# Ten of twenty gathers moved behind the first layer's first result, in a recommendation tower on eight cores

## The chip, the cores and the metric

One Trainium2 chip, all eight cores, one program. Each core computes 64 of the 512 rows; the cores do not speak with each other. The time is device microseconds of the slowest core, the median of several executions. Cores 0 to 3 are one die, cores 4 to 7 the other.

## What is computed

For each of 512 samples, 39 embedding rows of 16 numbers are looked up in 39 tables. Two layers of pairwise products follow, then a small perceptron:

```python
e = jnp.stack([tbl_m[ids[:, m]] for m in range(39)], axis=1)      # 512, 39, 16
x1 = relu(einsum('bhd,bmd,shm->bsd', e,  e, W1) + b1)             # 512, 128, 16
x2 = relu(einsum('bhd,bmd,shm->bsd', x1, e, W2) + b2)
z = concatenate([x1.sum(-1), x2.sum(-1), dense_ctx], axis=-1)     # 512, 272
h = relu(z @ W_top1 + b_top1); h = relu(h @ W_top2 + b_top2); y = h @ W_top3
```

## The kernel before, in words

A core's 64 samples are cut into three parts of 16, 16 and 32 (`E`, L37). A column is one number of the 16 of one sample, so a core has 1024 columns: 256, 256 and 512 in the three parts, eight tiles of 128 in all.

**Gathers.** All 39 tables stand in one HBM tensor. GpSimd adds the table starts to the ids (L305) and issues 20 indirect DMAs (L307 to L312), each of 128 rows of 64 bytes: 5 for part 0, 5 for part 1, 10 for part 2 (`FH`). Each part has its semaphore, `gathered[c]`. GpSimd's later work is additions: ScalarE scales a matmul bank into one of six `scaled` buffers (L521) and GpSimd adds it to `part` (L322), 31 of them, with two folds at the end of each pair (L328, L331).

**From gather to layer 1.** For part c, VectorE spreads the gathered rows (`set_apart`, L354, two instructions), TensorE turns them with 32 small instructions (`turn`, L560), ScalarE writes the high half of the turned values (`x_high_part`, L496) and VectorE the low half (L362). TensorE then repeats rows by selection matrices (`repeat`, L575): first one factor, which ScalarE copies (L500), then seven others, which VectorE multiplies with the first (`product`, L372). TensorE contracts the seven products with W1 (`layer1`, L585), VectorE adds the bias and clips to x1 (L378, semaphore `x1_ready`), ScalarE and VectorE split it into high and low (L508, L383). `scalars` (L595) and `copy_scalars` (L504) bring x0 to columns.

**Layer 2.** Eight tiles in four pairs; for each pair ten groups of four fields, for each group two halves (one tile each): 80 banks, three matmuls a bank (L625, L626, L629). Group numbers run on over the pairs: `at = pair * 10 + g`. Half of the banks are read by VectorE, which multiplies and adds each field into `acc` (L404), half by ScalarE, which scales for GpSimd. Pair 0 is part 0, pair 1 is part 1, pairs 2 and 3 are part 2. The banks rotate over five of the eight PSUM banks, over six once `at` is past `X1_AT[LAST]` (L245). Pooled sums of x1 (L389), the end of a pair's x2 (L412 to L426), TensorE's pooling of x2 (L638) and the perceptron (L703, L711, L716) complete it.

**The order written by hand.** Part 0's layer 1 runs alone. The steps of parts 1 and 2 are strewn behind the groups of layer 2, each engine's `layer1_behind(at)`: `TURN_AT` is the group behind which part 2 is turned (VectorE's spreading stands one group earlier, L431), `FIRST_AT` the group of the first factor, `SECOND_AT` that of the first product, and x1 is finished at `X1_AT = SECOND_AT + 6 + 1` (L100). Each engine runs its queue in order. A pair's first matmuls wait for x1's high half of their part (L611), the third of them for the low half (L628). VectorE also takes the weights' low halves of groups 3 to 9 between the banks of pair 0 (L345).

**SyncE's queue.** It loads ids, three pieces of W2, then waits for part 0's gathers and loads seven more (L286) and the biases; it waits for all gathers of part 2 (L289) and then issues six loads for the perceptron.

Of the kernel before, what the change touches and what calls it, by code (L numbers as in the profile page):

```python
# [37 lines left out]
CHUNKS = len(E)  # L38
LAST = CHUNKS - 1
MP = 40  # L40
F = [P // e for e in E]
FH = [MP // f for f in F]
EX = [slice(sum(E[:c]), sum(E[:c + 1])) for c in range(CHUNKS)]
ROWS = [sum(FH[:c]) for c in range(CHUNKS + 1)]
# [48 lines left out]

TURN_AT = (None, -1, 3)
FIRST_AT = (None, 0, 8)
SECOND_AT = (None, 1, 9)  
LAG = (None, 1, 1)
X1_AT = tuple(at if at is None else at + L1_TILES - 1 + lag for at, lag in zip(SECOND_AT, LAG))  # L100
WARM = (0, 0, 0)
# [3 lines left out]
def fields(g):  # L105
    return range(MG * g, min(MG * (g + 1), M))


def build(nc, args, out):
# [4 lines left out]
    with ExitStack() as ctx:  # L114
        def sb(name, shape, dt=F32):
            return ctx.enter_context(nc.sbuf_tensor(name, shape, dt))

        def sem(name):
            return ctx.enter_context(nc.semaphore(name))
# [22 lines left out]
        rows_sb = sb("rows_sb", [P, ROWS[-1]], I32)  # L142
        emb = sb("emb", [P, ROWS[-1], D])
# [43 lines left out]
        gathered = [sem(f"gathered{c}") for c in range(CHUNKS)]  # L187
# [15 lines left out]
        x1_ready = sem("x1_ready")  # L203
# [23 lines left out]
        def act_scaled(bank):  # L227

            return ACT_ORDER.index(bank) + 1
# [5 lines left out]
        def pool_added(bank):  # L235

            return POOL_ORDER.index(bank) + 1

        def last_of(order, pair):
            return [bank for bank in order if bank[0] == pair][-1]  # L240
# [39 lines left out]
        @block.sync  # L280
        def _(sp):
            sp.dma_start(ids_sb[:], ids.rearrange("p (k n) -> p k n", k=2)).then_inc(ids_in, 16)
            for n in range(GROUPS):
                if n == EARLY:
                    sp.wait_ge(gathered[0], 16 * FH[0])
                sp.dma_start(w2_raw[:, pieces(n)], w2[:, pieces(n)]).then_inc(w2_in[n], 16)  # L286
            sp.dma_start(b1_sb[:], b1).then_inc(small_in, 16)
            sp.dma_start(b2_rep[:], bass.AP(b2.tensor, 0, [[0, P], [1, S]])).then_inc(small_in, 16)
            sp.wait_ge(gathered[LAST], 16 * FH[LAST])  # L289
            sp.dma_start(dense_sb[:], dense_t).then_inc(mlp_in, 16)  # L290
            sp.dma_start(wt1_z_sb[:], wt1_z.rearrange("(k p) n -> p k n", p=P)).then_inc(mlp_in, 16)
            sp.dma_start(wt1_d_sb[:], wt1_d).then_inc(mlp_in, 16)
            sp.dma_start(wt2_sb[:], wt2.rearrange("(k p) n -> p k n", p=P)).then_inc(mlp_in, 16)
            sp.dma_start(bt2_sb[:], bass.AP(bt2.tensor, 0, [[1, P], [P, O2]]), allow_slow_non_contiguous=True).then_inc(mlp_in, 16)
            sp.dma_start(wt3_sb[:], bass.AP(wt3.tensor, 0, [[1, P], [P, O2]]), allow_slow_non_contiguous=True).then_inc(mlp_in, 16)

            sp.wait_ge(y_ready, 1)
            sp.dma_start(out.rearrange("b o -> o b"), y_sb[:]).then_inc(y_out, 16)
            sp.wait_ge(y_out, 16)

        @block.gpsimd
        def _(pool):

            pool.wait_ge(ids_in, 16)
            nc.gpsimd.tensor_tensor(rows_sb[:], ids_sb[:, 0, :], ids_sb[:, 1, :], ALU.add).then_inc(rows_ready, 1)  # L305
            pool.wait_ge(rows_ready, 1)
            for c in range(CHUNKS):  # L307
                for n in range(ROWS[c], ROWS[c + 1]):
                    nc.gpsimd.indirect_dma_start(  # L309
                        out=emb[:, n, :], out_offset=None, in_=tables,  # L310
                        in_offset=bass.IndirectOffsetOnAxis(ap=rows_sb[:, n:n + 1], axis=0)
                    ).then_inc(gathered[c], 16)  # L312


            for pair in range(PAIRS):
                for bank in [bank for bank in POOL_ORDER if bank[0] == pair]:
                    _, g, half = bank
                    t, n, width = 2 * pair + half, pool_added(bank), len(fields(g)) * S
                    pool.wait_ge(scaled_ready, act_scaled(bank))
                    if n > 1:  # L320
                        pool.wait_ge(part_added, n - 1)
                    nc.gpsimd.tensor_tensor(part[:, t, 0:width], part[:, t, 0:width],  # L322
                                            scaled[:, (n - 1) % SCALED_RING, 0:width], ALU.add).then_inc(part_added, 1)
                if pair == PAIRS - 1:
                    break
                tiles = slice(2 * pair, 2 * pair + 2)
                pool.wait_ge(part_added, pool_added(last_of(POOL_ORDER, pair)))
                nc.gpsimd.tensor_tensor(part[:, tiles, 0:2 * S], part[:, tiles, 0:2 * S], part[:, tiles, 2 * S:4 * S],  # L328
                                        ALU.add).then_inc(part_folded, 1)
                pool.wait_ge(part_folded, 2 * pair + 1)  # L330
                nc.gpsimd.tensor_tensor(part[:, tiles, 0:S], part[:, tiles, 0:S], part[:, tiles, S:2 * S],  # L331
                                        ALU.add).then_inc(part_folded, 1)

        @block.vector
        def _(dve):
# [12 lines left out]
            def set_apart(c):  # L348
                dve.wait_ge(fold_in, 16)
                dve.wait_ge(gathered[c], 16 * FH[c])  # L350
                shape = [P, F[c], FH[c], D // APART]
                for part_d in range(APART):
                    ds = slice(part_d * D // APART, (part_d + 1) * D // APART)
                    nc.vector.tensor_tensor(  # L354
                        emb_apart[:, c, :, ds].rearrange("p (f j) d -> p f j d", f=F[c]),
                        emb[:, None, ROWS[c]:ROWS[c + 1], ds].to_broadcast(shape),
                        fold_sb[:, MASK[E[c]]].rearrange("p (f j d) -> p f j d", j=1, d=1).to_broadcast(shape),
                        ALU.mult).then_inc(apart_ready, 1)

            def x_low_part(c):  # L360
                dve.wait_ge(x_high_ready, c + 1)
                nc.vector.tensor_tensor(x_split[X_LOW:X_ROWS, COLS[c]], turned(c), x_split[0:MP, COLS[c]].bitcast(F32),  # L362
                                        ALU.subtract).then_inc(x_low_ready, 1)

            def product(c, j):
                n, rep = c * L1_TILES + j, c * REPS + 1 + j
                dve.wait_ge(first_ready, c + 1)
                dve.wait_ge(rep_made, rep + 1)
                factor = rep_bank_of(c, 1 + j)
                if n >= PROD_RING:  # L370
                    dve.wait_ge(prod_used, n - PROD_RING + 1)
                nc.vector.tensor_tensor(prod[:, n % PROD_RING, 0:WIDTH[c]], first[:, COLS[c]], factor, ALU.mult  # L372
                                        ).then_inc(prod_ready, 1)
# [54 lines left out]
            def layer1_behind(at):  # L428

                for c in range(1, CHUNKS):  # L430
                    if c > 1 and at == TURN_AT[c] - 1:  # L431
                        set_apart(c)
                    if c > 1 and at == TURN_AT[c]:
                        x_low_part(c)
                    if 0 <= at - SECOND_AT[c] < L1_TILES:
                        product(c, at - SECOND_AT[c])
                    if at == X1_AT[c]:
# [45 lines left out]
        def _(act):  # L483
# [9 lines left out]
            def x_high_part(c):  # L493
                act.wait_ge(x_cleared, 1)
                act.wait_ge(x_turned, c + 1)
                nc.scalar.copy(x_split[0:MP, COLS[c]], turned(c)).then_inc(x_high_ready, 1)  # L496

            def first_factor(c):
                act.wait_ge(rep_made, c * REPS + 1)
                nc.scalar.copy(first[:, COLS[c]], rep_bank_of(c, 0)).then_inc(first_ready, 1)  # L500
# [23 lines left out]
            def layer1_behind(at):  # L524
                for c in range(1, CHUNKS):
                    if c > 1 and at == TURN_AT[c]:
                        x_high_part(c)
                    if at == FIRST_AT[c]:
                        first_factor(c)
# [22 lines left out]
        def _(pe):  # L552
# [103 lines left out]
            def layer1_behind(at):  # L656
                for c in range(1, CHUNKS):
                    if at == TURN_AT[c]:
                        turn(c)
                    if at == FIRST_AT[c]:  # L660
                        repeat(c, 0)
                        scalars(c)
                    j = at - SECOND_AT[c]
                    if 0 <= j - LAG[c] < L1_TILES:
# [134 lines left out]
```

## Time and profile before

| | us |
|---|---|
| median of three runs (lowest, highest) | 139.56 (139.33, 141.2) |
| the profiled execution | 139.68 |
| its span on core 1, the longest | 136.5 |
| spans of cores 0 to 3 | 132.6, 136.5, 131.7, 136.2 |
| spans of cores 4 to 7 | 118.4, 118.5, 121.0, 118.0 |

A span goes from a core's first instruction to its last; the execution's own time also holds what lies around it. Engines in the rows: PE is TensorE's matmuls, PEld its weight loads, DVE VectorE, ACT ScalarE, POOL GpSimd, SP SyncE; a q behind a name is the engine's own queue, here its DMA issues. A row of a stretch gives its window and length, then the busy time (and the count) of PE, PEld, DVE, ACT and POOL, TensorE's granted clock, the busy share of the DMA engines and GB/s.

### The profile page before, as it was taken

The numbers are of one execution on the slowest core, as the hardware profiler recorded it, in microseconds if no ns is written. First come the engines' busy times: TensorE is split into PE (matmuls) and PEld (weight loads), VectorE is DVE, ScalarE is ACT, GpSimd is POOL, SyncE is SP. The second block draws the span as 40 slices with busy tenths as digits, with TensorE's granted clock in tenths as the row PEclk, the third lists the DMA queues.
The fourth block names the chain that finished last, engine by engine and source line by source line (L and its number), as shares of the span: only waits on it lengthen the run. The fifth ranks groups of instructions, "written<-read, shape, count | busy, mean of one in ns | idle before, by whom it ended". The sixth has DMA issues, their size and how long they took to land.

```text
span 136.2 us, 1619 instructions; the slowest of 8 cores (118.0 to 136.5 us)
## 1 busy us (share of the span) xinstructions
PE 95.1 (70%) x470; PEld 74.6 (55%) x470; DVE 84.1 (62%) x231; ACT 53.5 (39%) x176; POOL 66.2 (49%) x62
## 2 busy tenths in 40 slices
PE   0000510000399996997999999999998999998784
PEld 0000500000278964875685766778876887886682
DVE  2105500000245489999989887859999979989211
ACT  2113000000390276064365363367886786870000
POOL 0378777780000003425648144737977797994000
PEclk9999999999999999999999999999999999999755
DMA  3981796101810000000000000000000000000000
GB/s 107 240 247 30 192 245 122 7 7 14 286 23 0 0 5 2 0 2 0 0 0 5 0 0 0 0 0 0 5 5 0 0 0 2 0 0 0 0 0 0
DMA packets 4423, 5.26 MB, mean 39 GB/s; under 512 B 1564, under 2 KB 2652, under 8 KB 4415
## 3 DMA queue, kind: packets, MB, share of 16 engines
q1 hardware_dynamic: 3254, 3.73, 10.2%
q10 hardware_dynamic: 521, 1.28, 3.3%
q0 software_dynamic: 640, 0.17, 1.8%
q8 instruction: 3, 0.05, 0.2%
q14 instruction: 5, 0.04, 0.1%
HBM read 5.17 MB, written 0.00 MB: 38 GB/s over the span
## 4 chain that ended last, share of the span: by engine, by line
PE 52%; another core or an unknown queue 16%; DVE 14%; DMA 7%; issue 6%; ACT 2%; SPq 1%; DVEq 0%; ACTq 0%
PE banks L585 11%; PE banks L625 10%; PE banks L629 10%; PE banks L626 10%; DMA w_raw<-in_w 7%; DVE acc L404 6%; PE banks L560 3%; PE banks L575 3%; PE banks L711 3%; DVE prod L372 2%; DVE w_low L345 2%; PE banks L703 1%; DVE x L423 1%; PE banks L638 1%
## 5 line engine op out<-in xcount | busy, mean ns | idle before, releaser
L322 POOL TENSOR_TENSOR part<-part,scaled 128x512 f32<-128x512 f32 (+1 forms) x31 | 39.9, 1286 | 47.1 <-ACT scaled L521 45.4
L521 ACT ACTIVATE scaled<-banks,x 128x128 f32<-128x128 f32 x121 | 34.0, 374 | 22.1 <-PE banks L629 22.0
L404 DVE SCALAR_TENSOR_TENSOR acc<-banks,x,acc 128x128 f32<-128x128 f32 x143 | 39.3, 340 | 1.8 <-PE banks L629 1.6
L625 PE MATMUL banks<-w_high,x_high 128*128 128x512 f32 (+1 forms) x80 | 32.2, 403 | 0.4 <-DVE acc L404 0.4
L629 PE MATMUL banks<-w_high,x_low 128*128 128x512 f32 (+1 forms) x80 | 31.2, 390 | 0.0
L626 PE MATMUL banks<-w_low,x_high 128*128 128x512 f32 (+1 forms) x80 | 31.0, 388 | 0.0
L575 PE MATMUL banks<-x_split,select_sb 104*117 104x256 f32 (+1 forms) x24 | 13.6, 591 | 18.7 <-DVE x_split L362 18.7
L309 POOL DMA_INDIRECT emb<-in_tables,rows_sb x20 | 19.6, 978 | 5.4 <-issue 5.1
L585 PE MATMUL banks<-prod,w_sb 117*128 117x256 f32 (+1 forms) x42 | 18.1, 520 | 3.1 <-DVE prod L372 3.1
L625 PEld LDWEIGHTS banks<-w_high,x_high 128*128 128x128 f32 x80 | 15.1, 188 | 5.2 <-DVE acc L404 1.4
L560 PE MATMUL banks<-fold_sb,emb_apart 128*40 128x16 f32 (+1 forms) x96 | 7.2, 229 | 15.1 <-issue 15.1
L629 PEld LDWEIGHTS banks<-w_high,x_low 128*128 128x128 f32 x80 | 15.0, 188 | 3.6 <-DVE x_low L383 0.3
L575 PEld LDWEIGHTS banks<-x_split,select_sb 104*117 104x117 f32 x24 | 5.0, 224 | 21.3 <-issue 20.2
L626 PEld LDWEIGHTS banks<-w_low,x_high 128*128 128x128 f32 x80 | 15.1, 188 | 3.0 <-issue 0.2
L560 PEld LDWEIGHTS banks<-fold_sb,emb_apart 128*40 128x40 f32 x96 | 7.0, 162 | 15.6 <-issue 15.3
L362 DVE TENSOR_TENSOR x_split<-banks,x_split 40x256 fp32r<-40x256 f32 (+1 forms) x3 | 1.5, 507 | 21.7 <-ACT x_split L496 21.6
L372 DVE TENSOR_TENSOR prod<-first,banks 117x256 f32<-117x256 f32 (+1 forms) x21 | 10.4, 504 | 4.9 <-PE banks L575 4.0
L496 ACT CAST x_split<-banks 40x256 fp32r<-40x256 f32 (+1 forms) x3 | 1.3, 437 | 27.3 <-remote 22.4
L585 PEld LDWEIGHTS banks<-prod,w_sb 117*128 117x128 f32 x42 | 7.9, 220 | 7.1 <-DVE prod L372 3.7
L521 ACT ACTIVATE part<-banks,x 128x128 f32<-128x128 f32 x32 | 9.0, 382 | 4.6 <-PE banks L629 4.6
L345 DVE TENSOR_TENSOR w_low<-w_raw,w_high 128x512 fp32r<-128x512 f32 (+1 forms) x10 | 9.1, 924 | 0.0
L491 ACT CAST w_high<-w_raw 128x512 fp32r<-128x512 f32 (+1 forms) x10 | 5.5, 608 | 6.9 <-DMA w_raw<-in_w 6.5
(43 smaller groups left out, 65.1 us busy)
## 6 DMA issues: line engine op xcount, KB each, us to landing
w_raw<-in_w SPq DMA_DIRECT2D x9, 256.0 KB, 7.6
wt_z_sb<-in_wt_z SPq DMA_DIRECT2D x1, 512.0 KB
wt_sb<-in_wt SPq DMA_DIRECT2D x1, 512.0 KB
w_fwd_sb<-in_w_fwd ACTq DMA_DIRECT2D x1, 409.5 KB
w_bwd_sb<-in_w_bwd ACTq DMA_DIRECT2D x1, 409.5 KB
select_raw<-in_select ACTq DMA_DIRECT2D x1, 396.5 KB
emb<-in_tables,rows_sb POOLq DMA_INDIRECT x20
w_raw<-in_w SPq DMA_DIRECT2D x1, 192.0 KB
```

What stands on the lines that cost most here:

```text
L309: nc.gpsimd.indirect_dma_start(out=emb[:, n, :], out_offset=None, in_=tables, in_offset=bass.IndirectOffsetOnAxis(ap=rows_sb[:, n:n + 1], ...
L322: nc.gpsimd.tensor_tensor(part[:, t, 0:width], part[:, t, 0:width], scaled[:, (n - 1) % SCALED_RING, 0:width], ALU.add).then_inc(part_adde ...
L345: nc.vector.tensor_tensor(w2_low[:, pieces(n)], w2_raw[:, pieces(n)], w2_high[:, pieces(n)].bitcast(F32), ALU.subtract).then_inc(w2_low_re ...
L372: nc.vector.tensor_tensor(prod[:, n % PROD_RING, 0:WIDTH[c]], first[:, COLS[c]], factor, ALU.mult).then_inc(prod_ready, 1)
L404: nc.vector.scalar_tensor_tensor(acc[:, odd, t, :], src, scalar, b2_rep[:] if opens and k == 0 else acc[:, odd, t, :], ALU.mult, ALU.add). ...
L521: last = nc.scalar.mul(dst[:, k * S:(k + 1) * S], l2_dst(bank)[:, k * S:(k + 1) * S], x0[:, t, m:m + 1])
L560: last = nc.tensor.matmul(turned(c)[:, d * E[c]:(d + 1) * E[c]], emb_apart[:, c, :, d], fold_sb[:, FOLD[E[c]]], start=True, stop=True)
L575: nc.tensor.matmul(rep_bank_of(c, i), select_sb[:, i * L1_ROWS:(i + 1) * L1_ROWS], x_split[:, COLS[c]], start=True, stop=True).then_inc(re ...
L585: nc.tensor.matmul(x1_bank[:, 0:WIDTH[c]], w1_sb[:, j, :], prod[:, n % PROD_RING, 0:WIDTH[c]], start=(j == 0), stop=(j == L1_TILES - 1)).t ...
L625: nc.tensor.matmul(dst, x1_high[:, tile], w2_high[:, cols], start=True, stop=False)
L626: nc.tensor.matmul(dst, x1_high[:, tile], w2_low[:, cols], start=False, stop=False)
L629: nc.tensor.matmul(dst, x1_low[:, tile], w2_high[:, cols], start=False, stop=True).then_inc(l2_made, 1)
```

## The change

Ten gathers of part 2 leave the first stream: GpSimd issues the ten of parts 0 and 1, waits for the first x1, issues five, and issues one more behind each of its first five additions. Part 2's spreading moves from group 2 to group 8, its turn from 3 to 9, its first factor from 8 to 10, its first product from 9 to 11, and so its x1 from 16 to 18.

```diff
-TURN_AT = (None, -1, 3)
-FIRST_AT = (None, 0, 8)
-SECOND_AT = (None, 1, 9)
+GATHERS_FIRST = 5
+TURN_AT = (None, -1, 9)
+FIRST_AT = (None, 0, 10)
+SECOND_AT = (None, 1, 11)
...
-            for c in range(CHUNKS):
+            def gather(c, n):
+                nc.gpsimd.indirect_dma_start(
+                    out=emb[:, n, :], out_offset=None, in_=tables,
+                    in_offset=bass.IndirectOffsetOnAxis(ap=rows_sb[:, n:n + 1], axis=0)
+                ).then_inc(gathered[c], 16)
+
+            for c in range(LAST):
                 for n in range(ROWS[c], ROWS[c + 1]):
-                    nc.gpsimd.indirect_dma_start(
-                        out=emb[:, n, :], out_offset=None, in_=tables,
-                        in_offset=bass.IndirectOffsetOnAxis(ap=rows_sb[:, n:n + 1], axis=0)
-                    ).then_inc(gathered[c], 16)
+                    gather(c, n)
+            pool.wait_ge(x1_ready, 1)
+            for n in range(ROWS[LAST], ROWS[LAST] + GATHERS_FIRST):
+                gather(LAST, n)
...
                     nc.gpsimd.tensor_tensor(part[:, t, 0:width], part[:, t, 0:width],
                                             scaled[:, (n - 1) % SCALED_RING, 0:width], ALU.add).then_inc(part_added, 1)
+                    if GATHERS_FIRST + n <= FH[LAST]:
+                        gather(LAST, ROWS[LAST] + GATHERS_FIRST + n - 1)
```

## Rows read from the trace of the kernel before

**Rows 1.** The view of the cores: span and mean granted TensorE clock.

```profile
core 1: 136.5 us, clock 0.969
...
core 5: 118.5 us, clock 0.959
core 6: 121.0 us, clock 0.945
```

**Rows 2.** The chain of work that ended last, core 1: start, length, what.

```profile
12.89 22.45 another core or an unknown queue
```

**Rows 3.** Timeline of core 1: start, length, engine, line, operation, [idle before <- releaser].

```profile
15.55 2.39 PE L560 MATMUL banks<-fold_sb,emb_apart 128*40 128x16 f32 x32 [15.55 <-DVE emb_apart L354]
...
18.11 0.94 POOL L309 DMA_INDIRECT emb<-in_tables,rows_sb  x1 [0.27 <-issue]
...
30.24 0.94 POOL L309 DMA_INDIRECT emb<-in_tables,rows_sb  x1 [0.27 <-issue]
32.59 0.30 SPq L290 DMA_DIRECT2D dense_sb<-in_dense_t  x1
...
35.43 0.36 ACT L496 CAST x_split<-banks 40x256 fp32r<-40x256 f32 x1 [22.54 <-remote]
```

**Rows 4.** Timelines of cores 0 (two rows), 2 and 5, ScalarE's and VectorE's.

```profile
23.13 0.37 ACT L496 CAST x_split<-banks 40x256 fp32r<-40x256 f32 x1 [10.10 <-remote]
...
32.99 0.42 DVE L372 TENSOR_TENSOR prod<-first,banks 117x256 f32<-117x256 f32 x1 [4.49 <-remote]
...
30.20 0.37 ACT L496 CAST x_split<-banks 40x256 fp32r<-40x256 f32 x1 [17.59 <-remote]
...
17.95 0.37 ACT L496 CAST x_split<-banks 40x256 fp32r<-40x256 f32 x1 [4.74 <-PE banks L560]
```

**Rows 5.** Busy time in stretches, two of core 1, one of core 5.

```profile
18.00:35.40 17.40, 0.00 (x0) 0.00 (x0) 0.00 (x0) 0.00 (x0) 10.38 (x11) 1.00 0.36 77
...
46.40:119.00 72.60, 69.48 (x319) 52.65 (x318) 65.09 (x182) 42.21 (x150) 40.89 (x34) 1.00 0.00 1
...
28.20:101.00 72.80, 69.67 (x319) 52.86 (x318) 65.33 (x183) 42.59 (x151) 44.20 (x37) 1.00 0.06 17
```

**Rows 6.** Timeline of core 5: low half of x1, last gather, first and fifth addition.

```profile
27.00 0.42 DVE L383 TENSOR_TENSOR x_low<-x,x_high 128x256 fp32r<-128x256 f32 x1 [0.47 <-ACT x_high L508]
...
30.46 1.36 POOL L309 DMA_INDIRECT emb<-in_tables,rows_sb  x1 [0.27 <-issue]
34.46 1.29 POOL L322 TENSOR_TENSOR part<-part,scaled 128x512 f32<-128x512 f32 x1 [2.64 <-ACT scaled L521]
...
46.87 1.29 POOL L322 TENSOR_TENSOR part<-part,scaled 128x512 f32<-128x512 f32 x1 [1.30 <-ACT scaled L521]
```

**Rows 7.** Timeline of core 5: the turn's place, and the start of pair 1.

```profile
36.55 1.96 DVE L354 TENSOR_TENSOR emb_apart<-emb,fold_sb 128x320 f32<-128x320 f32 x2
...
37.43 2.43 PE L560 MATMUL banks<-fold_sb,emb_apart 128*40 128x32 f32 x32
...
52.75 1.32 DVE L383 TENSOR_TENSOR x_low<-x,x_high 128x256 fp32r<-128x256 f32 x1 [0.54 <-ACT x_high L508]
...
53.01 0.33 PE L629 MATMUL banks<-w_high,x_low 128*128 128x384 f32 x1
...
53.59 0.39 PE L625 MATMUL banks<-w_high,x_high 128*128 128x512 f32 x1
```

**Rows 8.** Timeline of core 5: x1 of part 2, and pair 2.

```profile
72.20 0.75 DVE L378 TENSOR_SCALAR x<-banks,b_sb 128x512 f32<-128x512 f32 x1 [0.95 <-PE banks L585]
...
73.64 0.69 DVE L383 TENSOR_TENSOR x_low<-x,x_high 128x512 fp32r<-128x512 f32 x1 [0.69 <-ACT x_high L508]
...
85.44 0.50 PE L625 MATMUL banks<-w_high,x_high 128*128 128x512 f32 x1 [0.42 <-DVE acc L404]
```

**Rows 9.** Timelines: a gather of core 1, a low half of core 5.

```profile
12.27 1.74 POOL L309 DMA_INDIRECT emb<-in_tables,rows_sb  x1 [0.27 <-issue]
...
30.32 0.68 DVE L345 TENSOR_TENSOR w_low<-w_raw,w_high 128x512 fp32r<-128x512 f32 x1
```

## The prediction, made before the changed kernel was run

> **What bounds the kernel now.** I read the cores first. The four of one die end 13 to 18 us after the four of the other: core 1 at 136.5 us, core 5 at 118.5 [rows 1]. All run the same program at nearly the same mean clock (0.969 and 0.959), so the difference is a wait. The profiled execution took 139.68 us, 3.2 more than core 1's span, and stands 0.1 us from the median of the runs, 139.56.
>
> The chain of waits of core 1 has one piece of 22.45 us for which it knows no releaser, ending as ScalarE starts the high half of the first part's turned embeddings, at 35.43 [rows 2]. What ScalarE waits for is TensorE's turn. The timeline has that done at 15.55 + 2.39 = 17.94, yet ScalarE starts 17.5 us later; on core 5 it starts at 17.95 [rows 3, 4]. The window 18 to 35.4 of core 1 has TensorE, VectorE and ScalarE at 0.00 busy and GpSimd at 10.38: only the gathers go on [rows 5]. So a handoff between two engines was delivered late. The delivery came at 30.2 on core 2 and 23.1 on core 0 (on core 3 as on core 1) [rows 4], and core 0 then lost more: its fourth product waited 4.49 us for a releaser that is not seen [rows 4]. On cores 4 to 7 nothing of this shows.
>
> What lies beside it: twenty gathers in one stream; the tenth is issued at 18.11, the last at 30.24 to 31.18, so one every 1.21 us [rows 3]. On core 1 the delivery is 4.2 us behind the last issue. SyncE, which waits for the last gather's landing, goes on at 32.59 [rows 3], so the delivery is 2.8 us behind that too. Ahead of 17 us the same engines hand over without delay while eight gathers have gone out. I read it as a congestion of deliveries on that die which the long stream of gathers builds up and which ends when the stream does. The trace shows the coincidence, not the mechanism.
>
> Behind the first x1 there is no such hole: on core 1 from 46.4 to 119, TensorE is busy 69.48 of 72.60 us, VectorE 65.09; on core 5 69.67 and 65.33 of 72.80 [rows 5]. That stretch is limited by both together.
>
> **The change, part by part.**
>
> *Ten gathers leave the start.* The first ten are issued as before, up to 18.11 + 0.94 = 19.05 on core 1; the other ten wait for x1, which itself stands behind the late handoff. Nothing changes before 19, so the handoff at 17.94 should still be caught. When is it let go? The same 4.2 us behind the last issue is 23.3; core 0 let go at 23.1 with gathers still running. The weight pieces issued beside the ten land around then, and a tail like core 1's 2.8 us behind the landings could make it 26. Bounds: 17.95 (never held) and 35.4 (nothing to do with the gathers). I take 24.0, near the two lower readings. Gain on core 1: 35.4 - 24.0 = 11.4 us.
>
> *The wait for x1 on GpSimd.* Queued behind it are five gathers, then the additions. The five take 5 x 1.21 = 6.1 us. x1 comes at about 26.5 on core 5, half a us ahead of its low half at 27.00; the first addition starts 7.9 us later, at 34.46, when its scaled bank is there [rows 6]. So 6.1 us fit into 7.9: cost 0, cover 1.8 us. The first five additions start between 34.46 and 46.87 [rows 6]; each is 1.3 to 1.6 us and gets a gather of 1.2 behind it. From the first to the end of the fifth are 13.7 us, and five additions with four gathers between them need some 12. GpSimd has that room, and the ring of six scaled banks takes a delay of 2 or 3 us before ScalarE feels it: cost 0. The tenth gather is issued at about 48.2 to 49.4 on core 5 and, by SyncE's release 1.4 us behind the last issue on core 1, has landed near 51. VectorE comes to spread it, in its new place, at about 52. Cover 1 us; if an addition slips by more, VectorE waits that much, 0 to 2 us.
>
> *SyncE's wait.* Behind the last landing are the six loads for the final layers. They move from 32.6 to about 51 on core 5's scale and have 50 us to land; their user comes behind the last pair's banks, at 101 or later [rows 5]. Cost 0.
>
> *The turn, six groups later.* At its old place the spreading takes VectorE 1.96 us and the turn TensorE 2.43 us, straight in the chain: the next bank's matmuls wait behind it [rows 7]. Removed: 2.4. At the new place it stands behind group 9. VectorE must first do x1 of the second part and its low half, which ends at 54.07 [rows 7]; 2.4 earlier that is 51.7. Half the spreading follows, about 1.0, so the turn starts at 52.7, while TensorE has been done with group 9 since 53.3 - 2.4 = 50.9 [rows 7]: 1.8 of waiting and 2.4 of turn. The group behind it, which starts at 53.59 now [rows 7], starts at about 55.1. Net: +1.5.
>
> *First factor and products, two groups later.* The same matmuls and products, at the same price, in groups 11 to 18 instead of 9 to 16. New is the distance to the third part: its x1 was done four groups ahead of its first use and is now done two. The x1, its high and low half run from 72.20 to 74.33, 2.1 us [rows 8]; between them and the use only group 19 is left, 6 matmuls whose rows say 0.33 each but which overlap by about half [rows 7], so 1.1 us. TensorE waits about 0.7 (the low half is needed by the third matmul only). VectorE's 0.75 + 0.69 us and two products now fall directly ahead of its pooled sum and the end of the second pair. At present TensorE loses 0.42 to that crowd, at 85.44 [rows 8]. Added load of about 2 us, partly caught up in TensorE's new wait: +0.3 between bounds of 0 and 2. Sum of the moved steps: 1.5 + 0.7 + 0.3 = +2.5, bounds 0 and +6.
>
> *GpSimd beside VectorE.* A gather beside VectorE adding two halves of weights took 1.74 instead of 0.94 [rows 9]; the other way, a low half of weights at 30.32 on core 5, where gathers go out until 31.8, took 0.68 [rows 6, 9]. So ten gathers in pair 0 cost at most 10 x 0.8 on GpSimd, inside its idle time, and nothing on VectorE. The Trainium skill (SBUF — State Buffer, section Who interferes with whom) says that a VectorE instruction with two SBUF inputs contends with a GpSimd instruction that reads SBUF and that the second one blocks for the whole instruction. By that rule each gather might push back one VectorE instruction; the rows just named do not bear that out for gathers. VectorE's low half of x1 takes 1.32 us beside an addition [rows 7] against 0.42 without one [rows 6], so for additions they do.
>
> **Sum.** Core 1: 24.0 + (136.5 - 35.4) + 2.5 = 127.6 us of span; plus 3.2 around it is 130.8 us.
>
> **Rivals.**
>
> *Nothing of the stall is left.* If the queue of deliveries drains at once when the stream ends (core 0's 23.1, with gathers still going, speaks for it; that nothing changes before 19 speaks against it), the slow die ends with the other. Then core 6, at 121.0 with a clock of 0.945, is last [rows 1]: 121.0 + 2.5 + 3.2 = 126.7 us.
>
> *The stall has nothing to do with the gathers.* Then it stays 17.5 us long and only the moved steps count: 139.7 + 2.5 = 142.2. For it: the delay differs from core to core (5, 12, 17, 17 us) though their gathers are alike, and the weight pieces are in flight when it starts. Against: cores 1 to 3 are held for 6 to 11 us after the weights are there, and all cores run freely once the last gather has landed.
>
> *The gathers hold handoffs at their new place (slower).* Place: the slow die, from x1 to the fifth addition, where TensorE, VectorE and ScalarE hand over every microsecond instead of once. Price: from what core 0 shows in the stream, 4.5 us for one held handoff, to core 1's 17.4. With a whole hold, 130.8 + 17 = 148; with three or four of core 0's size, 144 to 149. It decides against the change from 8.8 us on. For it: 23 to 33 us had only gathers going, and core 0 was held in it. Against: the eight gathers ahead of 17 us held nobody; here five go at once and five stand 2 to 6 us apart, so nothing builds up.
>
> A smaller one inside the forecast: the spreading waits for the tenth gather on a core whose additions are late, and 130.8 becomes 133.
>
> **How the numbers follow.** The forecast (a hold that ends between 21 and 27 us) has 0.53, from 128 to 134; nothing left 0.20, from 124.5 to 128; unrelated 0.13, at 140 to 143; held at the new place 0.14, from 136 to 150. A measurement of this kernel tells 2% from no change, that is 136.8 and 142.4. Faster: 0.53 + 0.20 and little else less some slip, 0.71; within: most of the unrelated case and a piece of the last, 0.16; slower: 0.13. The range that holds 8 in 10 reaches from the case of nothing left to the unrelated one, 124.5 to 142.
>
> **What would show it.** In the profile after: ten gathers to 19, none until x1; on cores 0 to 3 ScalarE's high half at 21 to 27 instead of 23 to 35; x1 on GpSimd's wait 9.4 us later; the dies 5 us apart instead of 16; TensorE idle about 2 us ahead of the turn in group 9 and 0.7 at the third part; SyncE's six loads near 51 to 58. Wrong would be: ScalarE still at 35; waits of several us without a known releaser between x1 and the fifth addition; a span behind x1 more than 6 us longer than now; VectorE's spreading waiting for the tenth gather.

## The result, and the profile after

The changed kernel takes 135.06 us (median; 134.42 to 135.33) against 139.44 for the kernel before on the same chip: ratio 0.968, interval 0.963 to 0.974, faster by 3.2%. The forecast was 130.8 us. It went the way that was forecast and inside the range, with half of the gain. The profiled execution took 134.42 us. Some executions run in a slower state, with one die longer at a lower clock: a ratio with an interval uses the others alone, a time in us is the median of all.

The view of the cores, after. The disturbed die is cores 4 to 7 here; in the profile of before it was 0 to 3.

```profile
core 1: 129.0 us, clock 0.918
...
core 5: 132.3 us, clock 0.920
...
die 0 (median of its cores): 128.7 us, clock 0.919
die 1 (median of its cores): 131.3 us, clock 0.927
```

Against [rows 1] the dies stand 3 us apart instead of 16 (forecast: 5). But no core ends at 118 to 121 any more: the undisturbed die ends 10 us later than it did. The timeline of core 5, one of the two slowest (columns as in [rows 3]):

```profile
17.54 0.94 POOL L310 DMA_INDIRECT emb<-in_tables,rows_sb  x1 [0.27 <-issue]
21.06 0.37 ACT L506 CAST x_split<-banks 40x256 fp32r<-40x256 f32 x1 [8.55 <-remote]
...
31.12 0.94 POOL L310 DMA_INDIRECT emb<-in_tables,rows_sb  x1 [12.64 <-DVE x L388]
...
40.27 1.27 POOL L330 TENSOR_TENSOR part<-part,scaled 128x512 f32<-128x512 f32 x1 [3.35 <-ACT scaled L531]
...
46.19 1.30 POOL L330 TENSOR_TENSOR part<-part,scaled 128x512 f32<-128x512 f32 x1
46.63 1.42 DVE L355 TENSOR_TENSOR w_low<-w_raw,w_high 128x512 fp32r<-128x512 f32 x1
...
53.37 1.10 POOL L310 DMA_INDIRECT emb<-in_tables,rows_sb  x1
...
56.94 0.30 SPq L291 DMA_DIRECT2D dense_sb<-in_dense_t  x1
57.81 1.29 DVE L393 TENSOR_TENSOR x_low<-x,x_high 128x256 fp32r<-128x256 f32 x1 [0.53 <-ACT x_high L518]
59.03 2.76 DVE L364 TENSOR_TENSOR emb_apart<-emb,fold_sb 128x320 f32<-128x320 f32 x2
60.45 2.72 PE L570 MATMUL banks<-fold_sb,emb_apart 128*40 128x32 f32 x32 [2.73 <-DVE emb_apart L364]
63.10 0.80 PE L635 MATMUL banks<-w_high,x_high 128*128 128x512 f32 x1
```

Read from the top: the tenth gather is out at 18.5 and GpSimd then idles 12.64 us until x1. The handoff of TensorE's first turn reaches ScalarE at 21.06, where core 1 had 35.43 in [rows 3]: the long hold is down to some 3.7 us. The five gathers fit ahead of the first addition (3.35 us of waiting left at 40.27), the tenth late gather is issued at 53.4, its landing lets SyncE go at 56.94, and VectorE comes to spread at 59.03: none of the covers broke. What did go wrong is at the bottom. TensorE stands 2.73 us for the spreading, which takes 2.76 us instead of 1.96 [rows 7], and the bank behind the turn starts 30.6 us behind the first bank instead of 25.4.

TensorE's granted clock in two stretches of core 5 (columns as in [rows 5]):

```profile
32.00:36.00 4.00, 4.00 (x19) 3.38 (x19) 2.14 (x6) 0.85 (x3) 2.92 (x5) 0.57 0.11 10
...
60.00:67.00 7.00, 6.46 (x44) 5.60 (x45) 4.87 (x11) 1.45 (x5) 2.26 (x2) 0.52 0.35 103
```

In both the clock is at or near its lower level, 1.2 GHz. Ahead of the second TensorE had stood still for 2.73 us. The first lies at the first banks of layer 2 and comes up again below; core 6 of the kernel before has it too. From the first turned high half to the end core 5 takes 132.3 - 21.06 = 111.2 us, where core 1 took 136.5 - 35.43 = 101.1. So 14.4 us were gained at the hold and 10.1 lost behind it, which leaves 4.2 in the span; what lies around it was 1.1 us shorter.

### The profile page after: what moved, and what is told of

Same layout as the page of the kernel before. It is cut to its first block, busy times and chain, and to the rows that moved or that the text cites. A ratio compares the mean times of both kernels' runs of the same rounds, so it can differ in the third digit from the quotient of the medians.

```text
span 132.3 us, 1619 instructions; the slowest of 8 cores (127.0 to 132.3 us)
## 1 busy us (share of the span) xinstructions
PE 100.0 (76%) x470; PEld 78.3 (59%) x470; DVE 85.6 (65%) x231; ACT 53.8 (41%) x176; POOL 67.1 (51%) x62
## 4 chain that ended last, share of the span: by engine, by line
PE 58%; DVE 17%; DMA 7%; issue 7%; another core or an unknown queue 5%; ACT 2%; SPq 1%; DVEq 0%; ACTq 0%
PE banks L635 12%; PE banks L639 11%; PE banks L595 11%; PE banks L636 11%; DMA w_raw<-in_w 7%; DVE acc L414 5%; PE banks L585 3%; DVE prod L382 3%; PE banks L570 3%; PE banks L721 3%; DVE emb_apart L364 2%; PE banks L648 2%; DVE w_low L355 2%; PE banks L713 1%
## 5 line engine op out<-in xcount | busy, mean ns | idle before, releaser
L330 POOL TENSOR_TENSOR part<-part,scaled 128x512 f32<-128x512 f32 (+1 forms) x31 | 39.4, 1271 | 30.0 <-ACT scaled L531 28.2
L635 PE MATMUL banks<-w_high,x_high 128*128 128x512 f32 (+1 forms) x80 | 33.6, 420 | 0.5 <-ACT x_high L518 0.5
L639 PE MATMUL banks<-w_high,x_low 128*128 128x512 f32 (+1 forms) x80 | 32.2, 402 | 0.0
L636 PE MATMUL banks<-w_low,x_high 128*128 128x512 f32 (+1 forms) x80 | 32.1, 401 | 0.0
L310 POOL DMA_INDIRECT emb<-in_tables,rows_sb x20 | 20.7, 1034 | 17.3 <-DVE x L388 12.7
L595 PE MATMUL banks<-prod,w_sb 117*128 117x256 f32 (+1 forms) x42 | 18.9, 543 | 5.7 <-DVE prod L382 5.7
L639 PEld LDWEIGHTS banks<-w_high,x_low 128*128 128x128 f32 x80 | 15.6, 195 | 4.0 <-DVE x_low L393 0.5
L636 PEld LDWEIGHTS banks<-w_low,x_high 128*128 128x128 f32 x80 | 15.7, 196 | 3.1 <-issue 0.2
L595 PEld LDWEIGHTS banks<-prod,w_sb 117*128 117x128 f32 x42 | 8.3, 229 | 10.1 <-DVE prod L382 5.5
L355 DVE TENSOR_TENSOR w_low<-w_raw,w_high 128x512 fp32r<-128x512 f32 (+1 forms) x10 | 9.7, 983 | 0.0
L414 DVE SCALAR_TENSOR_TENSOR acc<-banks,x,b_rep 128x128 f32<-128x128 f32 x8 | 2.8, 348 | 6.6 <-PE banks L639 6.6
```

The source lines that it names most:

```text
L310: nc.gpsimd.indirect_dma_start(out=emb[:, n, :], out_offset=None, in_=tables, in_offset=bass.IndirectOffsetOnAxis(ap=rows_sb[:, n:n + 1], ...
L355: nc.vector.tensor_tensor(w2_low[:, pieces(n)], w2_raw[:, pieces(n)], w2_high[:, pieces(n)].bitcast(F32), ALU.subtract).then_inc(w2_low_re ...
L414: nc.vector.scalar_tensor_tensor(acc[:, odd, t, :], src, scalar, b2_rep[:] if opens and k == 0 else acc[:, odd, t, :], ALU.mult, ALU.add). ...
L595: nc.tensor.matmul(x1_bank[:, 0:WIDTH[c]], w1_sb[:, j, :], prod[:, n % PROD_RING, 0:WIDTH[c]], start=(j == 0), stop=(j == L1_TILES - 1)).t ...
L635: nc.tensor.matmul(dst, x1_high[:, tile], w2_high[:, cols], start=True, stop=False)
L636: nc.tensor.matmul(dst, x1_high[:, tile], w2_low[:, cols], start=False, stop=False)
```

## The experiments

Two measures serve for all of them, on every core. The *hold* is ScalarE's start of the first turned high half less the end of TensorE's turn (before, core 1: 35.43 - 17.94 = 17.5), given as the range over the held die; on the other die it is 0.1 us everywhere. The *rest* is the core's span less the start of the first bank of layer 2 (before, core 5: 118.5 - 28.2 = 90.3), given as the median of a die's four cores. Both come from the profiled executions. late_products_only and weights_wait_turn ran once each.

| kernel | hold, held die | rest, undisturbed die | rest, held die | time, us | before, same chip |
|---|---|---|---|---|---|
| before | 5 to 18 | 90.2 | 90.1 | 139.44 | |
| changed | 2.4 to 3.7 | 99.6 | 99.3 | 135.06 | 139.44 |
| changed_again | 3.0 to 3.8 | 99.1 | 99.3 | 135.04 | 140.41 |
| late_products_only | 15 to 19 | 93.0 | 93.5 | 143.40 | 140.90 |
| late_steps_only | 9 to 18 | 96.2 | 95.4 | 145.48 | 140.41 |
| ten_at_once_turn9 | 3.0 to 3.9 | 96.0 | 102.2 | 138.83 | 140.90 |
| changed_with_warm | 2.6 to 3.8 | 96.4 | 97.4 | 133.09 | 140.41 |
| ten_at_once_turn6 | 2.6 to 3.5 | 92.1 | 96.3 | 132.68 | 140.41 |
| gathers_wait_turn | none | 94.4 | 101.1, a second hold in it | 134.67 | 140.90 |
| weights_wait_turn | 10 to 18 | 91.0 | 92.0 | 142.92 | 140.90 |
| changed_with_pause | none | 98.1 on cores 0 to 3, 97.3 on 4 to 7 | | 133.09 | 140.29 |
| split_turn7 | 1.6 to 3.7 | 92.7 | 94.0 | 129.67 | 140.29 |
| pause_split_turn7 | none | 92.5 on cores 0 to 3, 94.7 on 4 to 7 | | 126.86 | 140.29 |

**Where the 10 us behind the hold come from.** First the new places alone, in the kernel before:

```diff
-TURN_AT = (None, -1, 3)
-FIRST_AT = (None, 0, 8)
-SECOND_AT = (None, 1, 9)
+TURN_AT = (None, -1, 9)
+FIRST_AT = (None, 0, 10)
+SECOND_AT = (None, 1, 11)
```

> All twenty gathers in the first stream as before, only the steps of the third part at their new places (turn 9, first factor 10, first product 11). Theory A, the place of the steps costs what was lost behind the first x1 (111 us from ScalarE's first turned high half to the end, against 100.6 before): a core of the undisturbed die ends near 127, the held die near 145, the time 145 to 149 us (ratio to before 1.04 to 1.07). Theory B, the gathers between GpSimd's additions cost it (longer additions of weights and spreading beside them): the undisturbed die near 121, the time 141 to 143 (ratio 1.01 to 1.025). Either way the hold of 12 to 17 us on one die stays, and the turn in group 9 starts without waiting for gathers.

Ratio 1.045, interval 1.031 to 1.060. The time is theory A's; the undisturbed die, at 125.5, stands between the two, so the places carry 6 of the 9 us and something else the rest. Core 7, with all gathers long landed, has the same wait and the same long spreading as the changed kernel:

```profile
52.03 2.75 DVE L354 TENSOR_TENSOR emb_apart<-emb,fold_sb 128x320 f32<-128x320 f32 x2
```

```profile
53.46 2.71 PE L560 MATMUL banks<-fold_sb,emb_apart 128*40 128x32 f32 x32 [2.70 <-DVE emb_apart L354]
```

The gathers are thus no part of that wait. Then only the first factor and the products two groups later, the turn at its old place:

```diff
-FIRST_AT = (None, 0, 8)
-SECOND_AT = (None, 1, 9)
+FIRST_AT = (None, 0, 10)
+SECOND_AT = (None, 1, 11)
```

> The kernel before with only the first factor at 10 and the first product at 11 instead of 8 and 9; the turn stays at 3, all gathers first. Measure: first bank to the end, 90.1 before, 94.6 to 96.2 with the turn late too. My term for it was +1.0 us: 91.1. If the late turn is the dear part, 90.5 to 92; if the short distance from the last product to the third part is, 94 to 96.

93.0, between the two cases, with cores from 91.8 to 94.0: by the medians the late products cost 2.8 and the late turn another 3.2 (96.2). Behind group 9 TensorE of core 5 now has three waits up to the third part, where the kernel before has one of 0.42 us [rows 8]; the last of the three is the one that I forecast:

```profile
53.86 0.50 PE L629 MATMUL banks<-w_high,x_low 128*128 128x512 f32 x1 [0.61 <-DVE x_low L383]
...
62.67 1.13 PE L585 MATMUL banks<-prod,w_sb 117*128 117x512 f32 x2 [0.89 <-DVE prod L372]
...
78.27 0.50 PE L625 MATMUL banks<-w_high,x_high 128*128 128x512 f32 x1 [0.50 <-ACT x_high L508]
```

For the gathers, all ten at once, steps at their changed places:

```diff
-GATHERS_FIRST = 5
+GATHERS_FIRST = 10
```

> The changed kernel with all ten late gathers at once behind the first x1, and none between the additions; steps at the changed places (turn 9, first factor 10, product 11). Measure: first bank of layer 2 to the end, 99.6 us in the changed kernel, 94.6 to 96.2 with only the steps late, 90.1 before. Theory F (the gathers between the additions cost 3 to 4 us beside VectorE's weights and spreading): it falls to 95 to 97. Theory G (any ten gathers in pair 0 cost it): 99 or more.

On the undisturbed die 96.0, as where the first stream runs only some 2 us into pair 0 (late_steps_only, 96.2), and 3.6 below the changed kernel: theory F. It is the gathers strewn between the additions that cost, not gathers in pair 0. With each gather the additions slip and fall beside VectorE's low halves of weights, which then take 1.3 to 1.7 us (the row at 46.63 above) where they take 0.68 alone [rows 9]. Not all of that is new: in the kernel before two of the seven low halves of pair 0 already take 1.6. Together the seven take 7.2 us before and 7.1 in late_steps_only, 9.0 to 9.1 on the undisturbed die of the changed kernel, and 5.4 to 5.9 there with ten at once. That this is the way in which the strewn gathers cost is read from such rows; no run took the slipping away alone. On the held die the same kernel is 3 us worse than the changed one, of which more below.

These medians mix cores that differ for another reason. On some cores of most kernels here the clock falls at the first banks of layer 2, behind the second part's turn and without a wait of TensorE ahead of it. In the kernel before core 6 has this (first row, granted clock 0.79) and core 5 has not (second row, 1.00):

```profile
29.00:37.00 8.00, 7.28 (x27) 5.78 (x27) 5.14 (x16) 4.08 (x15) 2.17 (x4) 0.79 0.23 56
...
29.00:37.00 8.00, 6.70 (x30) 4.83 (x29) 7.27 (x20) 4.86 (x18) 4.00 (x4) 1.00 0.26 72
```

It costs 1.5 us, and no run shows what brings it to one core and not to another; three of the four undisturbed cores of the changed kernel have it and one of the four before. Also, from the first bank of the last group (group 39) to the end every core takes 13.8 to 15.2 us, without an order by kernel. From the first bank of layer 2 to the first of group 39, undisturbed dies, in us:

| kernel | cores without that fall | cores with it |
|---|---|---|
| before | 75.4 | 76.9 |
| late_products_only | 77.8 | 79.3 |
| late_steps_only | 80.8, 81.1 | 82.2, 83.5 |
| ten_at_once_turn9 | 80.2, 80.4 | 81.4, 81.6 |
| changed and changed_again | 83.2 to 83.5 | 84.4 to 84.6 |
| changed_with_warm | 81.4 | 82.8, 82.9 |

So the late products cost 2.4 us and the late turn 3 (on one core 4); ten gathers at once take 0.6 off, and strewing five of them costs 3. Of the 9.4 us between the medians some 7.8 are the change's; the rest is that fall of the clock and the scatter of the end.

The clock has its share. Matmuls of 128 columns fill TensorE's wait ahead of the late turn:

```diff
+                    if c > 1 and at == TURN_AT[c]:
+                        for _ in range(14):
+                            nc.tensor.matmul(banks[:, 2, 0:P], w2_raw[:, 0:P], w2_raw[:, 0:P], start=True, stop=True)
                     if at == TURN_AT[c]:
                         turn(c)
```

> The changed kernel with 14 idle-time matmuls of 128 columns ahead of the turn in group 9, so that TensorE doesn't stand still there (it stood 2.7 us and the granted clock was at its lower level from 60 to 67 us). Theory C, the clock has a share in what was lost: the clock stays at 1.0 there, the turn and group 10 take half their time, the time falls by 2 to 3.5 us to 131.5 to 133. If not: within 1 us of 135.

133.09 against 135.04 for the changed kernel beside it, 1.95 us, just short of the 2 to 3.5 expected; the rest falls by 2 to 3 us, like cores compared by 1.5 to 2.1. The granted clock of core 7 is 1.00 from 52 to 60 us, and there the fillers (x28 records, two for each) run into the turn without a gap:

```profile
51.86 3.29 PE L670 MATMUL banks<-w_raw 128*128 128x128 f32 x28
55.07 2.43 PE L570 MATMUL banks<-fold_sb,emb_apart 128*40 128x32 f32 x32
```

So of the 3 us of the late turn and the 3 of the strewn gathers, some 2 are matmuls at the lower clock behind a standstill. And the changed kernel once more, beside them:

> The changed kernel unaltered, beside the others on the same chip: 134 to 136 us, ratio 0.96 to 0.975, a hold of 3 to 4 us on one die and none on the other.

135.04 us, ratio 0.969 with an interval of 0.959 to 0.980.

**What holds the handoff.** The trace of before showed gathers and weights together when the hold begins. Each was made to wait in the kernel before:

```diff
             for c in range(CHUNKS):
+                if c == 1:
+                    pool.wait_ge(x_low_ready, 1)
                 for n in range(ROWS[c], ROWS[c + 1]):
```

> The kernel before with one wait more: GpSimd issues the first five gathers, waits until the first part's turned low half is written, and issues the other fifteen behind it in one stream. Theory D (the running stream of gathers holds the handoff of TensorE's turn): the turn, done near 17.5 us, reaches ScalarE at once on all eight cores (0.1 us instead of 12 to 17), and a hold may come later, while the fifteen go out. Theory E (the seven pieces of W2 in flight hold it): one die is still held for several us at the turn.

ScalarE's high halves on core 1, of part 0 and of part 1:

```profile
17.62 0.36 ACT L498 CAST x_split<-banks 40x256 fp32r<-40x256 f32 x1 [5.49 <-PE banks L562]
...
40.92 0.36 ACT L498 CAST x_split<-banks 40x256 fp32r<-40x256 f32 x1 [12.43 <-remote]
```

At the first turn no core is held. The fifteen gathers that now go out behind it, from 18.7 on, hold the *next* turn on the same die's cores, by some 12 us. Even so this one wait brings 134.67 us against 140.90 beside it, about as much as the whole change. Why the other die's rest is 94.4 us here was not followed. The weights' turn:

```diff
                     sp.wait_ge(gathered[0], 16 * FH[0])
+                    sp.wait_ge(x_low_ready, 1)
```

> The kernel before with SyncE's seven later pieces of W2 issued only once the first part's turned low half is written; the gathers as before. Theory D: one die is still held, 5 to 17 us at the turn, as long as gathers go out (to 31 us), and a time of 139 us or more. Theory E: the turn reaches ScalarE at once on all cores, the dies end within 3 us of each other, time near 125 to 128.

```profile
35.40 0.36 ACT L497 CAST x_split<-banks 40x256 fp32r<-40x256 f32 x1 [23.13 <-remote]
```

```profile
36.31 3.16 SPq L287 DMA_DIRECT2D w_raw<-in_w  x7
```

Core 1 is held to 35.40; the seven weight pieces are issued only behind that, and its DMA engines are 0.09 busy from 17 to 35 us, against 0.36 before [rows 5]. Theory E falls; theory D stands.

**A second stream can hold again.** Ten at once with the turn drawn forward, the products at their old places:

```diff
-GATHERS_FIRST = 5
-TURN_AT = (None, -1, 9)
-FIRST_AT = (None, 0, 10)
-SECOND_AT = (None, 1, 11)
+GATHERS_FIRST = 10
+TURN_AT = (None, -1, 6)
+FIRST_AT = (None, 0, 8)
+SECOND_AT = (None, 1, 9)
```

> The ten late gathers all go out at once behind the first x1 (12 us of GpSimd's time), the turn stands at group 6, first factor at 8, first product at 9 as before. Theory A (place of the steps): the stretch from the first turned high half to the end falls from 111 to 102 to 104 us, the time is 126 to 129 (ratio 0.90 to 0.93). Theory B (gathers in pair 0): the same ten gathers still stand there, so 108 to 112 us and a time of 132 to 136. If ten gathers in one stretch hold handoffs, a wait of several us without a known releaser shows between x1 and group 4, and the time is 135 or more.

The undisturbed die has a rest of 92.1, and its core 5 theory A's stretch: 120.4 - 18.4 = 102.0 us. The held die misses it. A hold in pair 0 is what happened, though the time stayed below the 135 that went with it. Core 1's waits from 31 to 55 us, and its clock after,

```profile
DVE acc L414 <- remote: 4.0, 1, 4.0
```

```profile
40.00:50.00 10.00, 6.77 (x18) 4.98 (x19) 6.97 (x19) 2.17 (x8) 5.38 (x5) 0.61 0.40 104
```

VectorE stood 4.0 us for a releaser that isn't seen, inside pair 0 and under the ten gathers, and the clock fell to 0.61. The other held cores have such waits too, on ScalarE or VectorE, of 1.0 to 7.0 us; in ten_at_once_turn9 three of the four held cores have them, of 2.5 to 4.8 us. This is my slower rival. The rest of the held die is 4 and 6 us above the other die's, a quarter to a third of the price of a whole hold. In the changed kernel no such wait stands behind x1 on any core: five at once and five apart stay below it.

**Putting it together.** The late gathers drawn forward, turn at 7, products at 9:

```diff
-TURN_AT = (None, -1, 9)
-FIRST_AT = (None, 0, 10)
-SECOND_AT = (None, 1, 11)
+TURN_AT = (None, -1, 7)
+FIRST_AT = (None, 0, 8)
+SECOND_AT = (None, 1, 9)
...
-                    if GATHERS_FIRST + n <= FH[LAST]:
-                        gather(LAST, ROWS[LAST] + GATHERS_FIRST + n - 1)
+                    for k in {1: (5,), 2: (6, 7), 3: (8, 9)}.get(n, ()):
+                        gather(LAST, ROWS[LAST] + k)
```

> The changed kernel with the five gathers between additions drawn together (one behind the first addition, two behind the second, two behind the third), the turn at group 7, first factor at 8 and first product at 9 as before. If the late places and the spread-out gathers are what cost 10 us behind the first x1, the stretch from the first bank to the end on the undisturbed die falls from 99 to 91 to 94 us; the hold of 3 to 4 us at the turn stays on one die; time 128 to 131 us, ratio 0.91 to 0.935. If four gathers behind two additions build up a hold again: a wait without a releaser in pair 0 and 133 or more.

129.67 us, with 92.7 on the undisturbed die and no second hold. Then the pause of gathers_wait_turn added to it:

```diff
             for c in range(LAST):
+                if c == 1:
+                    pool.wait_ge(x_low_ready, 1)
                 for n in range(ROWS[c], ROWS[c + 1]):
```

> The same with one wait more: part 1's five gathers go out only when part 0's turned low half is written. Theory D: no hold at the turn on any core (0.1 us), the dies within 2 us of each other; part 1's gathers land 1 to 2 us late for their spreading. Time 2 to 3 us below that of the kernel without the pause: 125.5 to 128.5 us.

126.86 us against 140.29 of the kernel before beside it, a quotient of 0.904 of the medians of all executions, and 6% ahead of the changed kernel by the quotients to before. No core is held at any handoff:

```profile
die 0 (median of its cores): 122.0 us, clock 0.950
die 1 (median of its cores): 123.6 us, clock 0.934
```

The pause alone in the changed kernel:

> The changed kernel with that one wait more and nothing else altered. Theory D: no hold at the turn on any core; the held die's release moves from 21 to 18 us, part 1's spreading may wait 1 to 2 us: time 132 to 134.5 us against 135.0. If the hold only moves to the next handoff under the stream, 135 or more.

133.09 us, ratio 0.949 with an interval of 0.936 to 0.962, against 0.968 for the changed kernel: some 2 us, measured on another chip. The hold did not move to the next handoff, because only five gathers follow.

## Why the prediction was right or wrong, point by point

- *The stream of gathers holds the handoffs of one die, and a shorter stream holds them less.* Right, and shown: the hold went from 5 to 18 us to 2.4 to 3.7, followed the gathers when they were moved, and not the weights. The unrelated rival is out. That this is congestion is still an argument: the runs show what sets the hold off, not what it is.
- *Let go at 24.0.* It was 20.5 to 21.1. I leaned on core 1's 4.2 us behind the last issue; the shorter stream ended 2.6 us ahead of the release (18.48 to 21.06). The gain there was 14.4 instead of 11.4. The rival in which nothing of the stall is left is wrong for the held die: 2.4 to 3.7 us stayed, until the pause took them.
- *GpSimd's wait, the covers, SyncE's loads.* Nobody waited for the late gathers, and the five fit ahead of the first addition. What I missed is that additions which start later are not free even though GpSimd has room: they fall beside other work of VectorE. I had costed the gathers between the additions at 0; it is 3 us (3.6 by the medians), a part of it through the clock. This is one of the two steps that failed.
- *The moved steps, +2.5 between 0 and +6.* This is the other step that failed, by some 3 us as well: the places alone cost 96.2 - 90.2 = 6.0 us by the medians, its upper bound, and 5.3 to 5.7 among like cores (on one 6.6). The turn was put at +1.5 and cost 3. The credit ahead of it did come, and was larger than the 2.4 us that I gave: in late_steps_only group 9 starts 20.45 us behind the first bank, before 23.85. But from there to group 10 are 6.8 us where there were 1.5: the spreading takes 2.8 us instead of 2.0, TensorE waits 2.7 for it instead of 1.8, and the turn and what is behind it run at the lower clock. In the changed kernel group 9 of core 5 starts 23.8 us behind the first bank because the fall of the clock there (1.5) and the strewn gathers (1.6) eat the credit up. First factor and products were put at 1.0 and cost 2.4. TensorE's wait at the third part is 0.50 us, close to the 0.7 that I gave:

```profile
89.62 0.50 PE L635 MATMUL banks<-w_high,x_high 128*128 128x512 f32 x1 [0.50 <-ACT x_high L518]
```

  The waits of 0.61 and 0.89 us ahead of it, which late_products_only shows, were not in my sum. Why these two arise was not followed; it stays open.
- *The clock.* No term for it stood in the sum. A standstill of 2 to 3 us was counted as 2 to 3 us, and what ran at 1.2 GHz behind it was left out.
- *Hold at the new place.* It exists, with ten at once, and is absent with five and five.
- *The sum.* Release 21.06 + rest of the way 111.2 + 2.1 around it = 134.4, against 24.0 + 103.6 + 3.2 = 130.8 forecast: the first term 2.9 too long, the second 7.6 too short, the third 1.1 too long. That the time fell well inside the range is in part luck: the first and third errors hid 4 us of the second.
- *The port.* By the Trainium skill (SBUF — State Buffer, section Who interferes with whom) a VectorE instruction with two SBUF inputs contends with a GpSimd instruction that reads SBUF. I had set the rule aside for the gathers, and that held: in ten_at_once_turn9 the low halves beside the running gathers of core 5 take 0.68 or 0.69 us. For the additions that the gathers push around the trace agrees (1.42 beside one, 0.68 without), and that was the part with a price.

## What to carry to other kernels

A hole in the chain without a releaser, on one die only, calls for the question what streams through it; pausing the stream for one handoff answers it in one run. Moving transfers out of the way is worth what the moved steps leave of it: cut the stream into short pieces, but keep the consumers at their places as nearly as the landings allow. And a wait ahead of dense TensorE work can cost more than its length: here 2.7 us of standstill had the lower clock behind it, and filling them took 2 us off the time. Cost both.

## What the runs showed of the hardware that was not expected

- With 9 or 10 indirect gathers of 128 rows issued 1.21 us apart, a semaphore handoff between other engines was late by 1.6 to 3.9 us on the cores of one die; with 20, by 5 to 19 us. With five, a pause, and five more, none was late. Behind a pause of some 12 us, ten at once made an engine wait 1.0 to 7.0 us for a releaser that isn't seen, and a stream of fifteen behind a pause of 5.6 us delayed a handoff by about 12 us. The other die showed nothing in any run. It is the update that is late, not the engine that waits for it: the update of that semaphore behind TensorE's turn is recorded at 35.35 on core 1 of the kernel before, and at 17.86 on core 5. Which resource it is remains open; the runs show only what sets it off. The Trainium skill (DMA: Bandwidth & Descriptors, section Why a DMA increments its semaphore by 16 and not by 1) says that for a transfer issued from GpSimd all 16 engines post their own increment; whether these increments are what crowds the handoffs no run here shows.
- On that die part of the records of the DMAs' semaphore increments is missing: 259 to 276 a core are there in the kernel before, against some 655 on the other die, 432 to 483 in the changed one, and 383 to 424 in pause_split_turn7, where nothing is held. So it is a rival left open that recording the execution has a part in the hold: spans were recorded for every execution here, and none tells whether the hold is there without.
- Which die is held goes with the chip in these runs, not with the execution or the kernel: in the experiments on one chip cores 4 to 7 are the slower die in all seven executions of the kernel before and in all four of split_turn7, on the two other chips cores 0 to 3 in every execution. The profile of before shows cores 0 to 3, and all four executions of the changed kernel beside it cores 4 to 7; on which chips these ran is not on record.
